# Ten subtractions placed just ahead of their use, and one expert's weights loaded after the last row store

## The edit

In the list of steps, the ten `xl` are due 1.7 us before the `agg` step of the same tile, 1.5 us apart; before they were due 2.7 us apart from a time in the query stage. In SyncE's program the load of expert 16 is issued after all three groups of row stores have landed; before it was issued between the second and the third.

```diff
--- before.py
+++ after.py
@@ -125,7 +125,7 @@
         base = first + 10 * turn * c
         for i in range(NT):
             if c == 0:
-                at(done + 3.4 + 2.7 * i, "xl", i)
+                at(base + turn * i - 1.7, "xl", i)
             at(base + turn * i - 2.0, "conv", c, i)
             at(base + turn * i, "agg", c, i)
         zb = base + (3.5 if c else 2.5)
@@ -1708,9 +1708,8 @@
             for e in (8, 9, 10, 12, 14, 15):
                 load_expert(e)
             for q, (i, e) in enumerate(GROUPS):
-                if q == 2:
-                    load_expert(16)
                 sp.wait_ge(sd_xx[q], 16 * (e - i))
+            load_expert(16)
             sp.wait_ge(sd_xg[1], 16)
             for e in (17, 18, 22):
                 load_expert(e)
```

## The program it belongs to

```python
xn = layernorm(x)
# GNN: sum of the neighbours' rows, two dense layers with batch norm
agg = segment_sum(xn[src], dst, N)
h = (1 + eps) * xn + agg
h = relu(batch_norm(h @ W1 + b1, g1, be1))        # 512 -> 1024
gnn = xn + relu(batch_norm(h @ W2 + b2, g2, be2)) # 1024 -> 512
# linear attention, 8 heads, feature map elu + 1
q, k, v = phi(xn @ Wq + bq), phi(xn @ Wk + bk), xn @ Wv + bv
mix = (q @ (k^T v)) / (q . sum(k)) @ Wp + bp
x = x + gnn + mix
# mixture of experts: 64 experts, 2 per token, chosen by hashed projections
t = layernorm(x)
y[e] = gelu(t[rows of e] @ W1[e]) @ W2[e]         # 512 -> 256 -> 512
out = x + mean over a token's two experts of y
```

## Baseline

| | |
|---|---|
| median of 3 runs | 546.96 us (546.58 to 547.36) |
| profiled execution, its own time | 547.36 us |
| its span | 545.5 us |
| TensorE busy | 528.1 us, 97% |
| VectorE busy | 346.7 us, 64% |
| ScalarE busy | 253.9 us, 47% |
| GpSimd busy | 90.7 us, 17% |
| granted TensorE clock, mean | 0.996 |
| TensorE busy, 110 to 120, 120 to 130 us | 10.00 of 10 us, 10.00 of 10 us |
| VectorE busy, 100 to 110, 120 to 130 us | 9.14 of 10 us, 9.36 of 10 us |
| TensorE busy, 145 to 175 us | 30.00 of 30 us |

### Its profile

How to read it: one execution, slowest core, us unless ns; L and a number is a source line. 1 busy time by engine, 2 the same in 40 slices (tenths; PEclk the granted TensorE clock), 3 DMA queues, 4 the chain that set the end, 5 groups by cost and what they waited for, 6 DMA issues and landing times.

```text
span 545.5 us, 8617 instructions
## 1 busy us (share of the span) xinstructions
PE 528.1 (97%) x2858; PEld 368.3 (68%) x2858; DVE 346.7 (64%) x985; ACT 253.9 (47%) x557; POOL 90.7 (17%) x119
## 2 busy tenths in 40 slices
PE   9899999999999999999999999998999999999896
PEld 7344444555599888899999999985555544544455
DVE  6978797889664655458886233497543544354677
ACT  4878487566455443046664221457433333243200
POOL 2304012000000000000000000004344443544210
PEclk9999999999999999999999999998999999999999
DMA  8600000000100009091009213987999999999978
GB/s 309 213 1 2 1 0 2 1 1 1 55 25 1 1 16 364 16 384 62 0 3 354 77 70 106 412 335 230 387 405 414 417 415 410 415 416 416 410 291 315
DMA packets 32426, 105.70 MB, mean 194 GB/s; under 512 B 4656, under 2 KB 10033, under 8 KB 25340
## 3 DMA queue, kind: packets, MB, share of 16 engines
q1 hardware_dynamic: 23852, 88.54, 42.0%
q0 software_dynamic: 4880, 9.78, 4.8%
q10 hardware_dynamic: 3648, 6.80, 3.4%
HBM read 93.48 MB, written 17.84 MB: 204 GB/s over the span
## 4 chain that ended last, share of the span: by engine, by line
PE 71%; DMA 9%; DVE 8%; issue 6%; POOL 2%; ACT 2%; DVEq 1%; ACTq 0%; POOLq 0%
PE PS L538 8%; PE PS L537 8%; PE PS L539 8%; PE PS L626 6%; PE PS L589 4%; PE PS L655 4%; PE PS L656 4%; PE PS L867 4%; PE PS L853 4%; PE PS L578 3%; PE PS L772 3%; DMA XG<-xx_rows,TIDX 3%; DMA BIG<-xx_rows,TIDX 3%; PE PS L615 3%; DMA KSUM<-xx_rows,TIDX 2%
## 5 line engine op out<-in xcount | busy, mean ns | idle before, releaser
L537 PE MATMUL PS<-ROUND 128*128 128x416 f32 (+3 forms) x232 | 83.9, 361 | 0.0
L538 PE MATMUL PS<-ROUND 128*128 128x416 f32 (+3 forms) x232 | 83.6, 360 | 0.0
L539 PE MATMUL PS<-ROUND 128*128 128x416 f32 (+3 forms) x232 | 83.4, 359 | 0.0
L867 PE MATMUL PS<-BIG 128*64 128x512 f32 x208 | 52.9, 593 | 0.2 <-DVE BIG L1293 0.2
L1107 DVE BATCH_NORM_STATS2 BST<-BIG 128x6 f32<-128x416 f32 (+1 forms) x36 | 20.7, 590 | 44.0 <-ACT BIG L1471 35.4
L537 PEld LDWEIGHTS PS<-ROUND 128*128 128x128 f32 (+1 forms) x232 | 43.5, 188 | 2.6
L539 PEld LDWEIGHTS PS<-ROUND 128*128 128x128 f32 (+1 forms) x232 | 43.6, 188 | 2.5
L538 PEld LDWEIGHTS PS<-ROUND 128*128 128x128 f32 (+1 forms) x232 | 43.5, 188 | 2.4
L655 PE MATMUL PS<-ROUND 128*128 128x416 f32 (+3 forms) x120 | 43.7, 364 | 0.0
L656 PE MATMUL PS<-ROUND 128*128 128x416 f32 (+3 forms) x120 | 42.2, 352 | 0.0
L987 DVE TENSOR_SCALAR BIG<-BIG 128x180 f16<-128x180 f16 (+20 forms) x157 | 42.2, 317 | 0.0
(11 more groups left out here) (276 smaller groups left out, 985.3 us busy)
## 6 DMA issues: line engine op xcount, KB each, us to landing
BIG<-in_we SPq DMA_DIRECT2D x46, 1024.0 KB
BIG<-in_we SPq DMA_DIRECT2D x12, 512.0 KB
y_rows<-KVB SPq DMA_DIRECT2D x19, 256.0 KB
BIG<-y_rows SPq DMA_DIRECT2D x9, 512.0 KB, 8.2
EXTRA<-in_we SPq DMA_DIRECT2D x4, 1024.0 KB
XA<-in_we SPq DMA_DIRECT2D x4, 1024.0 KB
BIG<-in_wqkvp SPq DMA_DIRECT2D x3, 1024.0 KB, 10.3
XA<-in_we SPq DMA_DIRECT2D x6, 512.0 KB, 29.3
```

What stands on the lines that cost most here:

```text
L537: mm(o, ah, bh, start=first, stop=False)
L538: mm(o, ah, bl, start=False, stop=False)
L539: return mm(o, al, bh, start=False, stop=last)
L867: ins = mm(PS[64 * j:64 * j + 64, b, :], HT[:, s, 128 * f2 + 64 * j:128 * f2 + 64 * j + 64], weights(2 * r + j, 1024 + 512 * f2, 512), sta ...
```

## On the chip

The edit cost 0.64% of the run time.

The change makes the kernel slower: 550.45 us in the median of six runs, against 547.14 us for the kernel before, a ratio of 1.0064 (95% interval 1.0043 to 1.0086). The profiled execution took 551.58 us, near the slow end of the six (548.93 to 551.72), so its trace shows somewhat more loss than the median. All twelve executions of this kernel on record lie between 548.93 and 552.79 us.

The account below looks back on a forecast made before the run. The prediction took the kernel as bound by TensorE nearly everywhere, 97% busy. It summed 546.96 + 1.0 (new wait) - 0.2 (VectorE ahead) + 0.1 (later load) = 547.9 us, range 546.5 to 549.2.

Parts of the forecast that it names:

- VectorE running ahead gives back 0.1 to 0.3 us: Stretch 103.7 to 133.3 us: ten subtractions of 0.68 us leave a full VectorE, gaining 0.1 to 0.3 us.
- the very wait behind the first reciprocal that was said not to move: Stretch 103.7 to 133.3 us: TensorE's wait of 0.85 us behind the first reciprocal of 2.76 us, unmoved by the edit.
- The first subtraction ends behind the second reciprocal, a new wait of about 1.0 us: Aggregation start: the subtraction ends near 144.9 us, TensorE starts at 143.94, so a new wait of about 1.0 us.
- The other nine fit into gaps, ahead of steps of about 1.5 us: Aggregation: the nine other subtractions fit where VectorE waits for ScalarE, ahead of steps of about 1.5 us.
- A wait costs its own length: Aggregation start: the new TensorE wait of about 1.0 us entered the forecast sum as +1.0 us.
- TensorE is busy without a break from there, so the shift reaches the end: From the aggregation's start on: TensorE has no break, so the shift of 0.7 to 0.9 us reaches the end.
- The later load adds -0.2 to +0.6 us: Expert 16's load, issued about 375.1 instead of 372.99 us, overlaps the first gathers: -0.2 to +0.6 us, likeliest +0.1.
- the way that was named to a slower time: First gathers: the shifted load delays them 1 us past the filler; with the new 1.0 us wait, 549.0 us.

## Looking back

### Why the prediction was wrong

It forecast 547.9 us, no difference beyond 0.2%, in a range of 546.5 to 549.2. The kernel took 550.45 us against 547.14, 3.3 us or 0.64% more, and outside the range.

**The main cause.** VectorE works in order, and the edit put the last two of the ten subtractions, of 0.68 us each, behind the third reciprocal, of 2.76 us. TensorE wanted the ninth tile of the aggregation 1.78 us before the subtraction for it was done. With the subtractions alone moved the kernel took 1.0044 times the time of before (549.54 us); with the same move but these two ahead of the reciprocal it took 1.0007 times (547.73 us), and the wait was gone from the trace. With the last two left behind the reciprocal and only the first one moved out of the way, the kernel still took 1.0047 times the time of before (549.52 us against 546.89). With all three ahead of their reciprocals it took 0.9982 times that time (0.9960 to 1.0004). The Trainium skill, page "TensorE: Matmul & The Clock Gate", section "Architectural detail: the array is 16× 32×32, not 1× 128×128", says that VectorE's queue is strictly first in, first out; the trace agrees, since VectorE stood idle for 1.81 us ahead of that reciprocal with the subtractions behind it ready to run.

**Step by step.**

- *VectorE running ahead gives back 0.1 to 0.3 us.* As forecast: TensorE's waits for the additions of the edge-count matrix went from 3.3 to 3.1 us. The 0.2 us came out of the very wait behind the first reciprocal that was said not to move: it was 0.67 us instead of 0.85.
- *The first subtraction ends behind the second reciprocal, a new wait of about 1.0 us.* Right in mechanism. The first aggregation matmul starts 0.98 us later behind the query products (3.55 us after their start instead of 2.57), but the second only 0.73 us later (3.81 instead of 3.08), and that is what the stage lost. Both steps were back, at 2.57 and 3.09 us, when that subtraction was put ahead.
- *The other nine fit into gaps, ahead of steps of about 1.5 us.* This step failed. Seven fit; the last two did not. Their rate was weighed (0.68 us of work for each 1.5 us step) but not what else stands in the queue up to the end of the ten. The third reciprocal begins in the middle of that stretch, and the prediction named only the first two. It begins at 157.13 us in the kernel before, so the trace had it to be read.
- *A wait costs its own length.* This was assumed and is false here. In two of the three profiled executions that held the wait with the load in either place, the granted clock fell from 1.00 to 0.50 right behind it, for about 4 us, and the stage took 30.0 us instead of 28.4; without the wait it takes 26.5. So the wait of 1.8 us costs 1.9 us or 3.5 us from one execution to the next. The times without a trace fit: with the subtractions alone moved, the five executions with a mean granted clock of 0.998 or more took 548.50 to 549.43 us and the five with 0.995 or less 549.64 to 553.28. Where in an execution the clock fell is known only for the profiled one.
- *TensorE is busy without a break from there, so the shift reaches the end.* Half right. Not without a break, as the wait of 1.78 us stands there. The shift did reach the routing: its products start at 348.5 us instead of 345.5. Of these 3.0 us, 0.5 were already there at 100 us, ahead of anything the edit touches, 0.2 were won back by 141 us, 0.7 came from the first subtraction and about 2 from the last two. The expert stage behind is not rigid: with the subtractions alone moved it took 180.5 us instead of 181.5, and with both edits 183.1 (one profiled execution of each).
- *The later load adds -0.2 to +0.6 us.* Not contradicted for the load alone: 546.62 against 547.01 us, ratio 0.9987 (0.9964 to 1.0009). The details were half right. The load went out 1.2 us later, not 2.1, because the stores had landed at 374.2 us, almost a microsecond before the gather was issued at 375.1. The stores did not land sooner. The 1 MB load did cross the first gather, which reached TensorE 4.4 to 4.6 us after its issue and not 3.3 to 3.4, and TensorE waited 0.8 to 0.9 us for it (in the kernel with the load alone moved, and in the one with both edits and three subtractions put ahead); with the load alone moved the long expert stage made that up, 181.6 us in all against 181.5. So the way that was named to a slower time, 549.0 us by a gather delayed 1 us past the filler, began as described, but with the load alone moved the time did not follow.

**What stays open.** How the 2.5 us of the subtractions divide is not settled. By the traces the first one delays TensorE by 0.7 us. By the medians, putting it ahead gained 1.5 us where the last two were already ahead (547.73 to 546.20 us), and nothing where they were not: 2.6 us over the kernel before, against 2.5 with all ten in the places of the change, measured on different chips. The full change measured 1.0064 (1.0043 to 1.0086) and the subtractions alone 1.0044 (1.0017 to 1.0072); the intervals overlap. Whether the load costs something when it comes with moved subtractions isn't settled. Against the kernel before on the same chip, moving the load alone changed the median by -0.4 us, but the kernel with both edits lost 3.3 us and the one with the subtractions alone 2.5, and with three subtractions put ahead it was +0.3 us with the later load (1.0009, 0.9995 to 1.0023) and -0.8 without (0.9982, 0.9960 to 1.0004). So about a microsecond may be the load's, on top of the 2.5 us that the subtractions cost by themselves. In the profiled execution of the changed kernel TensorE waited 2.4 us for the first gather and then ran real work at half clock until 389 us, and its expert stage took 183.1 us; no run shows what in that stage takes the time.

### What to carry to other kernels

When work is moved "just ahead of its use" on an engine that works in order, write out that engine's queue over the whole stretch of uses and find each long instruction in it: the slack of a just-in-time step must be larger than the longest instruction that can stand in front of it, together with the time that this instruction may itself wait for its input (here steps due 1.7 us ahead, against a reciprocal of 2.76 us with 1.81 us of waiting ahead of it). Taking work out of a busy stretch of an engine that isn't the bottleneck gains only what the bottleneck waits for there (here 0.2 us). A new wait of TensorE may cost more than its length, by a fall of the clock behind it (here 3.5 us for a wait of 1.8).

### What the runs showed of the hardware

- A single gap of 1.78 us in a stretch of full work was followed by a fall of the granted clock from 1.00 to 0.50 in two of three profiled executions, and not in the third. TensorE's matmuls then started every 0.35 us instead of every 0.19, and it came back within about 4 us. The two values are the levels of 1.2 and 2.4 GHz that the Trainium skill, page "TensorE: Matmul & The Clock Gate", section "Part 1: The HAM clock gate (the "warmup" mystery)", gives; the trace agrees as far as its windows read 0.50 or 1.00, with a value between, as 0.94 or 0.79, only where the level changed inside one.
- At the gaps ahead of the experts the clock fell in the filler in some executions (2.94 us for nine filler products, and 3.29 in another kernel) and not in others (2.11 us). Where it fell in the filler the first expert's products ran at full clock (1.95 us). Where the filler took 2.11 us they ran at half clock in two kernels (3.68 and 3.63 us, behind waits of 2.4 and 1.3 us for the gather) and at full clock in two others (behind waits of 1.1 and 0.9 us).
- A reciprocal of 128x416 float32 values took 2.76 us on VectorE, against 0.59 us for a subtraction of the same shape (line 1050; the reciprocal reads from PSUM, the subtraction does not).
- A gathered tile of 128 rows reached TensorE 3.3 to 3.4 us after GpSimd issued the gather when a 1 MB load had been issued 2.1 us ahead of it, and 4.4 to 4.6 us when that load had been issued 1.0 us ahead.
